# Residual of the first query chunk added after its attention tiles, block-wise reload of H, and spread loads of P, in a fused attention and FFN kernel

**Trace summary.** How to read it: one execution, slowest core, us unless ns; L and a number is a source line. 1 busy time by engine, 2 the same in 40 slices (tenths; PEclk the granted TensorE clock), 3 DMA queues, 4 the chain that set the end, 5 groups by cost and what they waited for, 6 DMA issues and landing times.

```text
span 1779.8 us, 31846 instructions; the slowest of 8 cores (1762.4 to 1779.8 us)
## 1 busy us (share of the span) xinstructions
PE 1692.5 (95%) x8028; PEld 783.9 (44%) x8028; DVE 1295.9 (73%) x1809; ACT 906.9 (51%) x1399; POOL 1086.6 (61%) x885
## 2 busy tenths in 40 slices
PE   3898989999999999999999999999996799999998
PEld 1443434444445444444444444444443344444443
DVE  6778988887667897778766776766774676676665
ACT  1345766666554554444543788885442233333333
POOL 2553667677445685555554677776665576666666
PEclk9899999999999999999999999999998899999999
DMA  7517655555434341132225333343127464333222
GB/s 211 165 60 224 196 159 166 164 172 177 143 113 162 120 137 60 36 109 92 83 72 163 101 122 116 116 134 101 36 82 221 154 201 157 100 109 107 76 92 101
DMA packets 115277, 227.42 MB, mean 128 GB/s; under 512 B 14496, under 2 KB 21664, under 8 KB 115104
## 3 DMA queue, kind: packets, MB, share of 16 engines
q1 hardware_dynamic: 115104, 225.40, 40.0%
HBM read 161.39 MB, written 63.96 MB: 127 GB/s over the span
## 4 chain that ended last, share of the span: by engine, by line
PE 90%; DMA 3%; DVE 2%; issue 1%; SPq 1%; ACT 1%; POOL 1%; DVEq 0%; POOLq 0%; ACTq 0%
PE PB L639 12%; PE PB L641 12%; PE PB L630 12%; PE PB L631 12%; PE PB L736 10%; PE PB L717 9%; PE PB L699 9%; PE PB L686 9%; PE PB L566 5%; DMA Q<-hq 1%; DMA XT<-xT 1%; DMA XNAT<-x 1%; SPq L1443 1%; PE PB L576 0%; DVE YP L1109 0%
## 5 line engine op out<-in xcount | busy, mean ns | idle before, releaser
L1308 POOL TENSOR_TENSOR ACC<-ACC,TMP 128x512 f32<-128x512 f32 x496 | 636.6, 1285 | 465.1 <-ACT TMP L843 464.6
L1109 DVE SCALAR_TENSOR_TENSOR YP<-PB,CST,YP 128x512 f32<-128x512 f32 x896 | 670.1, 748 | 215.8 <-PE PB L631 176.0
L843 ACT ACTIVATE TMP<-PB,CST 128x512 f32<-128x512 f32 x496 | 340.0, 686 | 665.9 <-PE PB L641 655.2
L1126 DVE SCALAR_TENSOR_TENSOR ACC<-PB,CST,ACC 128x512 f32<-128x512 f32 x496 | 370.6, 747 | 191.3 <-PE PB L641 172.9
L639 PE MATMUL PB<-Y,Q 128*128 128x512 bf16 x1024 | 390.6, 381 | 22.4 <-DMA Q<-hq 19.3
L630 PE MATMUL PB<-H,Q 128*128 128x512 bf16 x1024 | 389.2, 380 | 17.3 <-DMA Q<-hq 8.0
L641 PE MATMUL PB<-Y,Q 128*128 128x512 bf16 x1024 | 390.3, 381 | 3.4 <-POOL Y L1298 3.4
L631 PE MATMUL PB<-H,Q 128*128 128x512 bf16 x1024 | 389.3, 380 | 0.0
L736 PE MATMUL PB<-PP,VT 128*128 128x512 bf16 (+2 forms) x960 | 266.6, 351 | 0.0
L699 PE MATMUL PB<-XC,BT 128*128 128x512 bf16 (+3 forms) x960 | 260.5, 347 | 0.0
L717 PE MATMUL PB<-WV,XC 128*128 128x512 bf16 x768 | 248.3, 380 | 0.0
(11 more groups left out here) (95 smaller groups left out, 1317.2 us busy)
## 6 DMA issues: line engine op xcount, KB each, us to landing
Q<-hq SPq DMA_DIRECT2D x192, 256.0 KB, 2.9
QST<-q SPq DMA_DIRECT2D x64, 512.0 KB, 5.9
hq<-Q SPq DMA_DIRECT2D x64, 256.0 KB, 2.7
XNAT<-x SPq DMA_DIRECT2D x16, 512.0 KB, 7.6
WST<-wqk SPq DMA_DIRECT2D x16, 512.0 KB, 9.5
XT<-xT SPq DMA_DIRECT2D x32, 256.0 KB, 6.3
hX<-XN SPq DMA_DIRECT2D x32, 256.0 KB, 2.6
HRR<-xT SPq DMA_DIRECT2D x32, 256.0 KB, 3.9
```

Of the source, the lines that this page charges most:

```text
L843: scalar.activation(TMP[u % 4][:], PB[ffn_bank(n)][:], AF.Identity, scale=sc).then_inc(a_f2, 1)
L1109: vector.scalar_tensor_tensor(YP[K % 2][:], PB[ffn_bank(n)][:], S1[:, k * 8 + g:k * 8 + g + 1], YP[K % 2][:], ALU.mult, ALU.add).then_inc( ...
L1126: vector.scalar_tensor_tensor(ACC[:, g, :], PB[ffn_bank(n)][:], sc, ACC[:, g, :], ALU.mult, ALU.add).then_inc(v_f2, 1)
L1308: gpsimd.tensor_tensor(ACC[:, g, :], ACC[:, g, :], TMP[u % 4][:], ALU.add).then_inc(g_acc, 1)
```

**Old kernel.**

| | us |
|---|---|
| median of 3 executions | 1778.74 (lowest 1777.91) |
| the profiled execution | 1781.32 |
| its span, slowest of 8 cores | 1779.8 |
| the other cores' spans | 1762.4 to 1775.9 |
| TensorE busy | 1692.5 (95%) |
| VectorE, GpSimd, ScalarE busy | 1295.9, 1086.6, 906.9 |

**Task.**

```
xn = layernorm(x)                                  # x: (8, 2048, 1024) f32
q, k, v = xn @ Wq + bq, xn @ Wk + bk, xn @ Wv + bv
s = where(causal, q @ k.T / 32, -1e30)
e = exp(s - max(s over the whole matrix))
attn = (e / sum(e over the whole matrix)) @ v      # one softmax for all pairs
h = layernorm(xn) * gamma + beta
w1 = (fc1_q - 128) * scales1                       # (1024, 4096), groups of 128
w2 = (fc2_q - 128) * scales2                       # (4096, 1024)
z = silu(h @ w1 + fc1_bias) @ w2 + fc2_bias
out = x + attn + (xn + 0.5 * z)
```

**Modification.** H is reloaded block by block: block g waits for the last fc1 tile of the chunk that reads it, not for the last fc1 tile of the whole chunk. The eight O tiles of chunk 0 are copied from PSUM by ScalarE (`oz`), scaled, without the residual; the residual (x transposed plus its normalised copy, HRR) of chunk 0 is loaded during the O tiles of chunk 1 and added to ACC by VectorE and GpSimd in four adds each (`x0add`). HRR[1] then serves chunk 0 and HRR[0] chunk 1. The loads of P for chunk 2 are set 6.5 slots apart after chunk 0's last O tile, in place of 1.5 slots apart right behind V; those of chunk 3 are set 5 slots apart.

```diff
-                    sp.append((SLOT1[K - 1, 7] + 1.1, "hld", ci * ND + g))
+                    sp.append((SLOT1[K - 1, g] + 1.1, "hld", ci * ND + g))
...
-        elif kind == "O":
+        elif kind == "O" and a > 0:
             extra.append((t - 1, "oev", a * ND + b))
...
-            ld = GEND[q - 1] - (8 if a == 0 else 12)
-            sp.append((ld, "hrld", u))
-            pool.append((ld + 6, "hx", u))
+            ld = GEND[q - 1] - 12
             if a == 0:
-                t0 = max(at["oev", u], SLOT2[3 * NF, b] + 1) + 3
+                act.append((t, "oz", b))
+                t0 = max(t, SLOT2[3 * NF, b] + 1) + 3
                 (dve if b % 2 == 0 else pool).append((t0, "o0add", b))
+                ld = GEND[GIDX["O", 1, b] - 1] - 2
+                (dve if b % 2 == 0 else pool).append((max(ld + 8.5, t0 + 1.3), "x0add", b))
...
+            sp.append((ld, "hrld", u))
+            pool.append((ld + 6, "hx", u))
...
-        elif m < 24:
+        elif m < 12:
             t = gend("V", 15, 1) + 1 + 1.5 * (m - 8)
+        elif m < 24:
+            t = gend("O", 0, 7) + 15 + 6.5 * (m - 12)
         elif m < 32:
-            t = SLOT2[3 * NF, 7] + 16 + (m - 24)
+            t = 1686 + 5 * (m - 24)
         else:
-            t = gend("O", 1, 7) + 1 + (m - 32)
+            t = max(1730, gend("O", 1, 7) + 1) + 5 * (m - 32)
         sp.append((t, "pld", m))
...
+        def oz(dt):                                # ScalarE
+            q = GIDX["O", 0, dt]
+            w.wait_ge(v_rz, 1)
+            w.wait_ge(p_a, q + 1)
+            scalar.activation(OZ[dt][:], PB[att_bank(q)][:], AF.Identity, scale=RZ[:]).then_inc(a_oz, 1)
...
+        def x0add(dt):                             # VectorE; GpSimd alike
+            w.wait_ge(g_hx, n_hx(dt) + 1)
+            w.wait_ge(v_oz, done["oz"])
+            w.wait_ge(v_f2, done["f2"])
+            vector.tensor_tensor(ACC[:, dt, :], ACC[:, dt, :], HRR[1][:], ALU.add).then_inc(v_x0, 1)
+            done["x0"] += 1
...
-            w.wait_ge(p_f, SLOT1[ci * NF - 1, 7] + 1)
+            w.wait_ge(p_f, SLOT1[ci * NF - 1, g] + 1)
...
-            if u >= 10:                            # hrld
-                w.wait_ge(g_ht, u - 2 - ND + 1)
-            elif u >= 2:
-                w.wait_ge(v_o, u - 1)
+            h = n_hx(u) % 2
+            if 0 < u < ND:
+                w.wait_ge((g_x0, v_x0)[u % 2], (u - 1) // 2 + 1)
+            elif u == 2 * ND + 1:
+                w.wait_ge(g_x0, 4)
+            elif ND < u <= 2 * ND:
+                w.wait_ge(g_ht, u - ND)
+            elif u > 2 * ND:
+                w.wait_ge(g_ht, u - ND - 1)
```

More of the change, by code:

```diff
@@ L311, in timetable @@
             t = exp_at(39) + 20 + m
+        elif m < 12:
+            t = gend("V", 15, 1) + 1 + 1.5 * (m - 8)
         elif m < 24:
-            t = gend("V", 15, 1) + 1 + 1.5 * (m - 8)
+            t = gend("O", 0, 7) + 15 + 6.5 * (m - 12)
         elif m < 32:
-            t = SLOT2[3 * NF, 7] + 16 + (m - 24)
+            t = 1686 + 5 * (m - 24)
         else:
-            t = gend("O", 1, 7) + 1 + (m - 32)
+            t = max(1730, gend("O", 1, 7) + 1) + 5 * (m - 32)
         sp.append((t, "pld", m))
@@ L500, in build_nc @@
     a_c, a_b, a_s, a_neg = sem("a_c"), sem("a_b"), sem("a_s"), sem("a_neg")
-    a_ex, a_ph, a_wv, a_v = sem("a_ex"), sem("a_ph"), sem("a_wv"), sem("a_v")
+    a_ex, a_ph, a_wv, a_v, a_oz = sem("a_ex"), sem("a_ph"), sem("a_wv"), sem("a_v"), sem("a_oz")
     v_set, v_wq, v_ac, v_bn, v_st = sem("v_set"), sem("v_wq"), sem("v_ac"), sem("v_bn"), sem("v_st")
@@ L506, in build_nc @@
     v_f1, v_f2, v_b, v_mx, v_gm = sem("v_f1"), sem("v_f2"), sem("v_b"), sem("v_mx"), sem("v_gm")
-    v_wv, v_v, v_zs, v_rz, v_o, v_oz = (sem("v_wv"), sem("v_v"), sem("v_zs"), sem("v_rz"),
-                                        sem("v_o"), sem("v_oz"))
+    v_wv, v_v, v_zs, v_rz, v_o, v_oz, v_x0 = (sem("v_wv"), sem("v_v"), sem("v_zs"), sem("v_rz"),
+                                              sem("v_o"), sem("v_oz"), sem("v_x0"))
     g_wk, g_wq, g_hl, g_hs, g_xl = sem("g_wk"), sem("g_wq"), sem("g_hl"), sem("g_hs"), sem("g_xl")
     g_yl, g_acc, g_hx = sem("g_yl"), sem("g_acc"), sem("g_hx")
-    g_mask, g_gm, g_v, g_pl, g_ht, g_oz = (sem("g_mask"), sem("g_gm"), sem("g_v"), sem("g_pl"),
-                                           sem("g_ht"), sem("g_oz"))
+    g_mask, g_gm, g_v, g_pl, g_ht, g_oz, g_x0 = (sem("g_mask"), sem("g_gm"), sem("g_v"), sem("g_pl"),
+                                                 sem("g_ht"), sem("g_oz"), sem("g_x0"))
     def n_f1d(K, g):
@@ L537, in build_nc, with n_hx @@
     STATS = [slice(12, 16), slice(8, 12), slice(0, 8)]
+    def n_hx(u):
+        return 2 * u + 1 if u < ND else 2 * (u - ND) if u < 2 * ND else u
     def ffn_bank(n):
@@ L662, in att_free @@
                 w.wait_ge(v_rz, 1)
+            elif a == 0:
+                w.wait_ge(a_oz, n)
             else:
-                w.wait_ge(v_o, n)
+                w.wait_ge(v_o, n - ND)
         def attention():
@@ L969, in prog_act @@
                 vhi(*i)
+            elif name == "oz":
+                oz(i)
             else:
@@ L974, in prog_dve @@
         w = Waits(vector)
-        done = {"st": 0, "f2": 0, "oz": 0}
+        done = {"st": 0, "f2": 0, "oz": 0, "x0": 0}
         def small_op(ins):
@@ L1124, in f2 @@
                 w.wait_ge(v_oz, done["oz"])
+                w.wait_ge(v_x0, done["x0"])
                 w.wait_ge(p_f, n + 1)
@@ L1173, in oev @@
             w.wait_ge(v_rz, 1)
[L1174 to L1184, removed]
+            f = HFR[(u - ND) % 3]
+            w.wait_ge(g_ht, u - ND + 1)
+            w.wait_ge(p_a, q + 1)
+            vector.scalar_tensor_tensor(f[:], PB[att_bank(q)][:], RZ[:], f[:], ALU.mult,
+                                        ALU.add).then_inc(v_o, 1)
         def o0add(dt):
-            w.wait_ge(v_o, dt + 1)
+            w.wait_ge(a_oz, dt + 1)
             w.wait_ge(v_f2, done["f2"])
@@ L1261, in prog_dve @@
                 o0add(i)
+            elif name == "x0add":
+                x0add(i)
             else:
@@ L1266, in prog_pool @@
         w = Waits(gpsimd)
-        done = {"acc": 0, "oz": 0}
+        done = {"acc": 0, "oz": 0, "x0": 0}
         def w_lo(ec):
@@ L1306, in acc @@
             w.wait_ge(g_oz, done["oz"])
+            w.wait_ge(g_x0, done["x0"])
             w.wait_ge(a_f2, n_f2(K, g))
@@ L1332, in hx @@
         def hx(u):
-            w.wait_ge(d_hr[u % 2], 32 * (u // 2 + 1))
-            gpsimd.tensor_tensor(HRR[u % 2][:], HRR[u % 2][:], HXR[u % 2][:], ALU.add).then_inc(g_hx, 1)
+            h = n_hx(u) % 2
+            w.wait_ge(d_hr[h], 32 * (n_hx(u) // 2 + 1))
+            gpsimd.tensor_tensor(HRR[h][:], HRR[h][:], HXR[h][:], ALU.add).then_inc(g_hx, 1)
         def ht(u):
@@ L1338, in ht @@
             w.wait_ge(d_hf[(u - ND) % 3], 16 * ((u - ND) // 3 + 1))
-            w.wait_ge(g_hx, u + 1)
-            gpsimd.tensor_tensor(f[:], f[:], HRR[u % 2][:], ALU.add).then_inc(g_ht, 1)
+            w.wait_ge(g_hx, n_hx(u) + 1)
+            gpsimd.tensor_tensor(f[:], f[:], HRR[n_hx(u) % 2][:], ALU.add).then_inc(g_ht, 1)
         def o0add(dt):
-            w.wait_ge(v_o, dt + 1)
+            w.wait_ge(a_oz, dt + 1)
             w.wait_ge(a_f2, n_f2(3 * NF, dt))
@@ L1347, in o0add, with x0add @@
             done["oz"] += 1
+        def x0add(dt):
+            w.wait_ge(g_hx, n_hx(dt) + 1)
+            w.wait_ge(g_oz, done["oz"])
+            w.wait_ge(g_acc, done["acc"])
+            gpsimd.tensor_tensor(ACC[:, dt, :], ACC[:, dt, :], HRR[1][:], ALU.add).then_inc(g_x0, 1)
+            done["x0"] += 1
         w.wait_ge(d_cst, 16)
@@ L1541, in hrld @@
                 w.wait_ge(d_res[i], 16 * 16)
-            if u >= 10:
-                w.wait_ge(g_ht, u - 2 - ND + 1)
-            elif u >= 2:
-                w.wait_ge(v_o, u - 1)
-            sync.dma_start(out=HRR[u % 2][:], in_=xT_h[dt, :, c * CW:c * CW + CW]).then_inc(d_hr[u % 2], 16)
-            w.wait_ge(g_hx, u - 1)
-            sync.dma_start(out=HXR[u % 2][:], in_=hX_h[c, dt]).then_inc(d_hr[u % 2], 16)
+            h = n_hx(u) % 2
+            if 0 < u < ND:
[6 more added lines that the diff above has]
+                w.wait_ge(g_ht, u - ND - 1)
+            sync.dma_start(out=HRR[h][:], in_=xT_h[dt, :, c * CW:c * CW + CW]).then_inc(d_hr[h], 16)
+            w.wait_ge(g_hx, n_hx(u) - 1)
+            sync.dma_start(out=HXR[h][:], in_=hX_h[c, dt]).then_inc(d_hr[h], 16)
         def hfld(u):
@@ L1559, in ost @@
             c, dt = divmod(u, ND)
-            w.wait_ge(v_o, u + 1)
+            w.wait_ge(v_o, u - ND + 1)
             sync.dma_start(out=out_h[dt, :, c * CW:c * CW + CW], in_=HFR[(u - ND) % 3][:]
```

**After the run.** The kernel now needs 1.1% less time.

| | before | after |
|---|---|---|
| median, us | 1779.26 | 1759.73 |
| lowest, us | 1777.91 | 1756.1 |
| span of the profiled execution, slowest core | 1779.8 | 1754.5 |
| spans of the other cores | 1762.4 to 1775.9 | 1747.1 to 1754.2 |

The ratio of the times is 0.9892, 95% interval [0.9865, 0.9919], about 19 us faster. The profiled execution after is the fastest of its four, so the two spans differ by more than the medians, 25.3 us.

A forecast was written before the change was run, and what follows sets the result against it. TensorE bounds the kernel almost everywhere, so only its stops, here for SyncE's queue, can pay. 1778.7 - 29.5 (waits) - 4 (clock) + 3 (new waits) = 1748, stated as 1747 us since the slowest core sets the time; range 1738 to 1761.

The forecast's parts named there:

- one story for all: Last chunk boundary: Q2 load queues behind residual loads awaiting O eviction and eight H loads; all four waits go nearly whole.
- 3 us of new short waits: Set against the gain: the Q2 load at the boundary still has only about 6 us before its use.
- 29.5 us of waits: Waits expected gone at the last two boundaries: Q2 15.4, Q1 8.0, Y 2.2, and Q2 near 946 us 3.9.
- The strongest case named for the other side: Chunk 1: adds wait for late residual loads eight times, holding PSUM evictions some 9 us each; about 1820 us; over 2% slower 0.03.
- 2 us after each long stop: Clock low (0.61 and 0.68) after the two long stops near the last boundary; 2 us given back at each, 4 us.
- the added work lies off TensorE's path: Eight residual adds on VectorE and GpSimd and eight ScalarE evictions fall in stretches with spare time.

**Why the prediction was right in its direction and its gain too large.**

The main cause of the measured gain of 19 us is that at the last chunk boundary, near 1345 us, the weight loads no longer stand in SyncE's queue behind the loads of chunk 0's residual: with that part on top of the block-wise reload of H the time fell from 0.9966 to 0.989 of before, about 13 us, and TensorE's wait for Q2 there from 13.9 to 2.7 us. That is net of its own cost, the residual adds that VectorE and GpSimd make in order, without which the changed kernel is about another 13 us faster (0.9892 to 0.982). The block-wise reload of H is worth 6 to 7 us (0.9966 alone, 0.9933 without it), and the spread of the P loads nothing that can be measured (0.989 without it, 0.9892 with it). The forecast was 1747 us, a gain of 32; the measured 1759.7 us lies inside the stated range of 1738 to 1761, but only by 1.3 us at its slow end.

- **What bounds the kernel: right.** The prediction said that only TensorE's stops can pay, and that SyncE's queue makes them. With H's reload and the residual moved, the long wait for the Q2 weights, 15.4 us near 1345 us, and the 3.9 us one near 946 us are gone.

- **Which part cures which stop.** The prediction gave one story for all. Tried apart: the block-wise reload of H on the kernel before removed the 946 us stop and left the long one at 13.9 us; time 0.9966 of before. Adding the later residual and ScalarE's evictions, with the P loads still at their old places, brought the long wait to 2.7 us and the time to 0.989. With everything but the H reload, Q2 waits of 4.8 and 5.3 us were left at the two boundaries and the time was 0.9933. So the 15.4 us were mostly SyncE waiting behind VectorE's O evictions, 19.7 us in the run with H alone, and only about 5 us the burst of eight H loads ahead of Q2. Whether the later loads or ScalarE's evictions did it was not run apart.

- **The step that failed: "3 us of new short waits".** The prediction took 29.5 us of waits as gone and set 3 us against them. In the profile of the changed kernel 12.5 us are left: fc1 for Q1 3.0, fc2 for Y 2.6, fc1 for VectorE 5.5, fc2 for VectorE 1.4. So 17.0 us came back where 26.5 were counted. The strongest case named for the other side, that the adds wait in VectorE's order for late residual loads and hold up PSUM evictions, is what happened, though in one stop of 3.4 to 5.5 us on each core and not eight of 9 us. The chain shows it: the residual add frees the single buffer at 1368.5 us, the next load needs 6.53 us, GpSimd's sums pile up behind it, VectorE waits 6.1 us for a sum, and fc1 gets its bank at 1390. SyncE, too, still waits up to 14.7 us for such an add, only now behind the weight loads of the boundary and not ahead of them. Without chunk 0's residual the kernel took 1745.5 us (0.9803), close to the 1747 forecast; without the adds alone, loads and sums kept, 1750.2 us (0.982). Moving the residual later with less space between the adds gave three such stops and no gain (0.9889). Taking the adds away also lets the next load go earlier, so how much of their price is VectorE's own wait, how much the later loads and how much the adds' own length (0.7 to 1.8 us each on VectorE) is not parted.

- **The clock: half of what was set, and elsewhere.** The prediction gave back 2 us after each long stop near the last boundary, 4 in all. But two stops are still there, and behind both the granted clock is low again: 0.59 between 1360 and 1366 us and 0.53 between 1390 and 1396 us, with matmuls 0.43 us apart instead of 0.22. That costs 6 x 0.41 + 6 x 0.47 = 5.3 us, nearly as much as before (11.5 us of matmuls at double distance there, so 5.7 us). Only the stop near 946 us, where none was forecast, gave clock back: 3.4 us of matmuls at double distance, so 1.6 us. Sum: 17.0 + 0.4 + 1.6 = 19.0 us. The medians differ by 19 us too, but the sum belongs to the two profiled executions, whose spans differ by 25.3 us. TensorE's 5500th weight load starts at 903.8 us before and at 898.7 after: 5.1 us stand ahead of both boundaries, where the change does nothing, and where the cores of one execution differ by as much (893.2 to 903.8 us before). From there to the 9000th weight load, behind both boundaries, 20.3 us are gained, of which the sum explains 19.0.

  For the two distances, the Trainium skill ("TensorE: Matmul & The Clock Gate", section "Wait — 56ns, not 53.3ns?") gives 426.7 and 215.7 ns from start to start for 512 columns at 1.2 and 2.4 GHz; the trace agrees with its 0.43 and 0.22 us.

- **The added work itself.** The prediction held that the added work lies off TensorE's path. For the sums and ScalarE's evictions that is so: with loads and sums but without the adds the kernel took 1750.2 us, with the loads alone 1751.7 us, and no wait of TensorE ends on ScalarE's evictions of O. The loads cost some 3 to 7 us (0.0017 to 0.0038 of the time), which is not clear of noise but is seen as a wait of 1.5 to 4.0 us for Q1 on each core. Least of all is it so for the adds: the one that ends the second stop takes 1.5 us, behind VectorE's wait of 6.1 us. The remaining wait for Y (2.7 to 3.7 us on the slowest core of these runs) is there with one buffer or two for the next chunk's residual, and without chunk 0's. In the run with two buffers GpSimd waits there for a residual load that SyncE issued behind a weight load; no run moved that load.

**What to carry to other kernels.**

When an in-order queue is late, look first at what the transfer ahead of the late one waits for: here a long weight wait came from loads ahead of it whose buffers came free only with VectorE's evictions of TensorE's own output, and a burst of transfers was the smaller part. Work that is moved off one in-order queue lands in another: an add placed by a fixed offset after its load makes VectorE stand still with everything behind it, so leave the add until its operand is there, or give the load a second buffer (neither was tried here), and count the round trip load, sum, add. Before summing gains from several stops, try the parts of a change alone; here one of three brought nothing.

**What the runs showed of the hardware.**

A stop does not always cost clock, and its length alone does not tell. In the kernel without chunk 0's residual each core waited 2.1 to 4.2 us for Y. In the stretch around it or right behind it, 1350 to 1366 us, the granted clock was 1.00 on two cores, which had stood 2.1 and 2.8 us, and 0.79 to 0.89 on the other six, one of which had also stood 2.8 us. In the changed kernel it was 0.53 for the 6 us after a stop of 5.5 us, near the lower of its two levels, 1.2 GHz, and 0.59 after two stops of 3.0 and 2.6 us. So taking away a stop with such a stretch behind it returns more than the stop itself, here by an estimated 6 x 0.47 = 2.8 us.

Sixteen residual loads that nothing used still cost TensorE a wait of 1.5 to 4.0 us for its Q1 block on every core: between 1336 and 1366 us, where stores of ACC and weight loads already run, the four weight loads took a median of 6.6 us to land in place of 3.7 us, though SyncE issued them no later.
